# Mixed messages kept in order of position, distances over 128 rows, and another order of work at the seam between two batches

**Profiler page.** One profiled execution on the slowest core, in us unless ns is written; L12 is line 12 of the kernel. 1 busy time (PEld: TensorE's weight loads), 2 busy tenths in 40 slices (PEclk: granted clock), 3 DMA queues, 4 the chain that ended last, 5 costly groups with the idle time before them and its releaser, 6 DMA issues.

```text
span 3073.3 us, 55139 instructions
## 1 busy us (share of the span) xinstructions
PE 2940.6 (96%) x21584; PEld 1397.4 (45%) x21584; DVE 1594.9 (52%) x3549; ACT 1024.5 (33%) x1963; POOL 620.1 (20%) x574
## 2 busy tenths in 40 slices
PE   6879999999999999999999999999999999999998
PEld 5753443625345362534536253453625436262542
DVE  3565462835547273554727356472645638264452
ACT  2552332524233252423325242332514234152421
POOL 1031220403122040311204031120402113030210
PEclk6988887969888797988989788897978889797887
DMA  5420020202002020200202020020201102020100
GB/s 188 121 74 24 30 68 7 84 7 69 31 13 85 7 85 7 70 28 9 91 7 84 7 67 32 7 91 7 85 7 58 40 8 84 14 77 14 42 29 21
DMA packets 110802, 144.30 MB, mean 47 GB/s; under 512 B 9657, under 2 KB 75577, under 8 KB 110522
## 3 DMA queue, kind: packets, MB, share of 16 engines
q1 hardware_dynamic: 107019, 137.72, 13.9%
q10 hardware_dynamic: 3504, 2.79, 0.4%
HBM read 118.78 MB, written 21.70 MB: 46 GB/s over the span
## 4 chain that ended last, share of the span: by engine, by line
issue 62%; PE 18%; POOL 15%; DVE 1%; ACT 1%; DMA 1%; POOLq 0%; SPq 0%; DVEq 0%; ACTq 0%
PE ps L1902 9%; POOL a_lo L1063 9%; PE ps L1841 2%; POOL m_lo L1056 2%; PE ps L1828 2%; POOL a_hi L1069 2%; POOL spectrum L1049 2%; POOL rstd L1039 1%; PE ps L674 1%; PE ps L719 1%; DMA w_raw<-in_weights 1%; PE ps L1751 1%; PE ps L1813 0%; PE ps L749 0%; PE ps L775 0%
## 5 line engine op out<-in xcount | busy, mean ns | idle before, releaser
L1063 POOL TENSOR_TENSOR a_lo<-E,a_hi 128x512 f16<-128x512 f32 x256 | 337.4, 1318 | 372.4 <-ACT a_hi L1144 372.3
L1841 PE MATMUL ps<-spectrum,wf_hi 128*128 128x65 f16 x7936 | 399.8, 193 | 0.0
L1841 PEld LDWEIGHTS ps<-spectrum,wf_hi 128*128 128x128 f16 x7936 | 379.0, 97 | 43.6 <-issue 20.6
L1841 PE MATMUL ps<-spectrum,wf_lo 128*128 128x65 f16 x3968 | 384.4, 193 | 0.0
L1841 PEld LDWEIGHTS ps<-spectrum,wf_lo 128*128 128x128 f16 x3968 | 361.3, 97 | 15.1
L1902 PE MATMUL ps<-E,w_hi 128*128 128x512 f16 x384 | 357.0, 1040 | 0.0
L1353 DVE SCALAR_TENSOR_TENSOR a_lo<-tr,a_lo 128x512 f32<-128x512 f32 x64 | 42.9, 691 | 543.7 <-ACT tr L1190 543.7
L1359 DVE SCALAR_TENSOR_TENSOR a_lo<-ps,a_lo 128x512 f32<-128x512 f32 x64 | 42.8, 689 | 507.8 <-PE ps L1902 507.8
L1902 PE MATMUL ps<-xc,w_hi 128*128 128x512 f16 x768 | 306.0, 514 | 0.0
L1408 DVE SCALAR_TENSOR_TENSOR E<-E,adj 128x512 f32<-128x512 f32 x256 | 220.3, 866 | 111.5 <-DMA adj<-in_adj_t 55.5
L1069 POOL TENSOR_TENSOR a_hi<-h_hi,a_lo 128x512 f32<-128x512 f16 x64 | 74.0, 1167 | 1008.2 <-ACT a_lo L1205 1008.2
(11 more groups left out here) (221 smaller groups left out, 4834.5 us busy)
## 6 DMA issues: line engine op xcount, KB each, us to landing
adj<-in_adj_t SPq DMA_DIRECT2D x256, 256.0 KB, 2.6
xrow<-in_x SPq DMA_DIRECT2D x16, 896.0 KB
tr<-in_x SPq DMA_DIRECT2D x32, 256.0 KB, 2.7
out<-c2f SPq DMA_DIRECT2D x32, 256.0 KB, 2.5
out<-tr SPq DMA_DIRECT2D x32, 256.0 KB, 2.9
w_raw<-in_weights SPq DMA_DIRECT2D x34, 128.0 KB, 3.6
turned_taps_d<-turned_taps SPq DMA_DIRECT2D x17, 256.0 KB, 3.7
tap_units<-turned_taps_d SPq DMA_DIRECT2D x9, 476.0 KB
```

Of the source, the lines that this page charges most:

```text
L1063: nc.gpsimd.tensor_tensor(a_lo[:, j % T], E[:, j % E_RING], a_hi[:, j % T], ALU.subtract).then_inc(pool_alo, 1)
L1841: ins = nc.tensor.matmul(dst, wt[:, w, m * P:(m + 1) * P], data[:, v, 0:WINDOWS], start=(n == 0), stop=(n == count - 1))
```

**Timings so far.**

- three runs: 3075.31 us (3061.26 to 3080.02)
- the profiled execution: 3075.15 us, span 3073.3 us
- mean granted TensorE clock: 0.84
- TensorE busy (matmuls): 2940.6 us, 96%
- VectorE busy: 1594.9 us, 52%
- ScalarE busy: 1024.5 us, 33%
- GpSimd busy: 620.1 us, 20%
- one batch, from its windows (1088.7 us) to the next ones (1265.1 us): 176 us

**Task.**

```python
def _L1_gnn_ref(x, ...):                      # layer 1; layer 0 is a small GCN on the first 25 nodes
    xc = transpose(x)                            # (16, 256, 1024)
    h = relu(bn1(conv1d(xc, conv1_w)))           # width 1
    h = bn2(conv1d(h, conv2_w, pad=8))           # width 17
    x_conv = transpose(relu(h + xc))
    s = x @ w_se.T + b_se                        # 3 columns
    dist = sq[:, :, None] + sq[:, None, :] - 2.0 * einsum('bnd,bmd->bnm', s, s)
    A = exp(-dist) * adj
    msg = relu(x @ w_msg.T + b_msg)
    x_nmp = einsum('bnm,bmd->bnd', A, msg)
    gi = concat([x_conv, x_nmp]) @ w_ih.T + b_ih
    gh = x @ w_hh.T + b_hh
    r = sigmoid(gi_r + gh_r)
    z = sigmoid(gi_z + gh_z)
    n = tanh(gi_n + r * gh_n)
    return (1 - z) * n + z * x

h = relu(layernorm(x)); x = x + _L0_gnn_ref(h, adj, ...)
h = relu(layernorm(x)); x = x + _L1_gnn_ref(h, adj, ...)
```

**Modification.** The mixed messages are written through `by_rest`, which puts column 256r + n at position 4n + r, and the gates read them contiguously. The distances take all 128 rows of the stacks: the left stack is 128 columns wide with zeros behind the 24, and the right one is read 128 columns wide. The ring of E shrinks from four to three. At the seam the order on TensorE becomes windows, messages, the finished rows of the batch before, two groups of products, stacks, distances; the message passing begins three groups later. VectorE, ScalarE and GpSimd follow that order: the last gate piece of the batch before goes between the window pieces, messages and embedding come behind them, and the weighings come later among the transform's steps.

```diff
@@ -80,7 +80,7 @@
-    E_RING = 4
+    E_RING = 3
@@ -824,8 +824,10 @@
-        RS = sb("RS", [P, T, STACK], BF16)
-        LS = sb("LS", [P, T, STACK], BF16)
...
+        RSF = sb("RS", [P, (T - 1) * STACK + P], BF16)
+        RS = RSF[:, 0:T * STACK].rearrange("p (t s) -> p t s", s=STACK)
+        LS = sb("LS", [P, T, P], BF16)
@@ -852,9 +854,9 @@
-        def in_order(row, h):
...
-            return row.rearrange("p (r n) -> p n r", r=FOUR)[:, h * P:(h + 1) * P, :]
+        def by_rest(row, h):
...
+            return row.rearrange("p (n r) -> p r n", r=FOUR)[:, 2 * h:2 * h + 2, :]
@@ -934,7 +936,7 @@
-        BANK_OUT = (0, 1, 4, 5)
+        BANK_OUT = (6, 7, 2, 3)
@@ -943,6 +945,9 @@
+        LAG = 3
+        PASS = 6
@@ -1057,6 +1062,7 @@
+                message_low(b)
@@ -1068,15 +1074,12 @@
-                if not last:
-                    message_low(b + 1)
...
-            for buf in (RS, LS):
+            for buf in (RSF, LS):
...
-            message_low(0)
@@ -1123,11 +1126,7 @@
-                wait(act, pe_in, 4 * b)
-                for i, dst in enumerate((RT, LT)):
-                    act.wait_ge(pe_stack, 2 * b + i + 1)
-                    nc.scalar.activation(dst[0:STACK], ps[0:STACK, BANK_STACK[i], :].bitcast(BF16), ACT.Copy).then_inc(act_stack, 1)
...
+                message(b)
@@ -1151,15 +1150,23 @@
+                copied(0)
+                wait(act, pe_in, 4 * b)
+                for i, dst in enumerate((RT, LT)):
+                    act.wait_ge(pe_stack, 2 * b + i + 1)
+                    nc.scalar.activation(dst[:], ps[:, BANK_STACK[i], :].bitcast(BF16), ACT.Copy).then_inc(act_stack, 1)
                 exponential(0)
                 exponential(1)
-                for s in range(2 * SPECIAL + 1):
-                    high(s)
+                for s in range(2, 2 * SPECIAL + 1):
                     if s % 2 == 0:
                         copied(s // 2)
-                    if s + 2 < PIECES:
-                        exponential(s + 2)
-                high(PIECES - 1)
+                    if s >= LAG:
+                        high(s - LAG)
+                        exponential(s - LAG + 2)
+                for j in range(2 * SPECIAL + 1 - LAG, PIECES):
+                    high(j)
+                    if j + 2 < PIECES:
+                        exponential(j + 2)
@@ -1169,7 +1176,7 @@
-                        nc.scalar.activation(n_hi[d][:, h * HALF:(h + 1) * HALF], ps[:, BANK_NMP[h][d], :], ACT.Copy,
+                        nc.scalar.activation(by_rest(n_hi[d], h), ps[:, BANK_NMP[h][d], :].rearrange("p (r n) -> p r n", r=2), ACT.Copy,
@@ -1237,15 +1244,12 @@
-                if not last:
-                    message(b + 1)
...
-            message(0)
@@ -1565,55 +1569,65 @@
-                        cut = slice(h * HALF, (h + 1) * HALF)
-                        nc.vector.scalar_tensor_tensor(n_lo[d][:, cut], ps[:, BANK_NMP[h][d], :],
-                                                       1.0 / ASCALE, n_hi[d][:, cut], ALU.mult, ALU.subtract).then_inc(n_done, 1)
+                        nc.vector.scalar_tensor_tensor(by_rest(n_lo[d], h), ps[:, BANK_NMP[h][d], :].rearrange("p (r n) -> p r n", r=2),
+                                                       1.0 / ASCALE, by_rest(n_hi[d], h), ALU.mult, ALU.subtract).then_inc(n_done, 1)
...
+                    if not first(b):
+                        if j == 1:
+                            gate_low(b - 1, 1 - p, 1, 1)
+                        if j == 2:
+                            gate_mix(b - 1, 1, 1)
+                        if j == 3:
+                            gate_result(b - 1, 1, 1)
+                for t in range(T):
+                    message(b, t)
+                embedding(b)
...
+                unit(0)
...
-                weigh(2)
-                unit(0)
-                weigh(3)
-                weigh(4)
...
-                weigh(5)
...
-                weigh(6)
+                weigh(2)
+                weigh(3)
...
-                weigh(7)
-                weigh(8)
+                weigh(4)
+                weigh(5)
...
-                weigh(9)
+                weigh(6)
...
-                weigh(10)
+                weigh(7)
...
-                weigh(11)
+                weigh(8)
...
-                weigh(12)
+                weigh(9)
...
-                weigh(13)
+                weigh(10)
...
-                weigh(14)
+                weigh(11)
...
+                turned(6)
+                weigh(12)
+                turned(7)
+                weigh(13)
+                ends()
+                weigh(14)
+                even_points()
...
-                turned(6)
-                turned(7)
-                ends()
-                even_points()
@@ -1666,21 +1680,6 @@
-                if not last:
-                    message(b + 1, 0)
-                    message(b + 1, 1)
-                    message(b + 1, 2)
-                gate_low(b, p, 1, 1)
-                if not last:
-                    message(b + 1, 3)
-                gate_mix(b, 1, 1)
-                if not last:
-                    message(b + 1, 4)
-                gate_result(b, 1, 1)
-                if not last:
-                    for t in range(5, T):
-                        message(b + 1, t)
-                    embedding(b + 1)
@@ -1695,10 +1694,10 @@
-            for t in range(T):
-                message(0, t)
-            embedding(0)
...
+            gate_low(B - 1, 1, 1, 1)
+            gate_mix(B - 1, 1, 1)
+            gate_result(B - 1, 1, 1)
@@ -1728,9 +1727,9 @@
+                if not final:
+                    pe.wait_ge(x_done, CHUNKS * (b + 2))
...
-                    if k == 2 and not final:
-                        pe.wait_ge(act_stack, 2 * (b + 2))
@@ -1797,9 +1796,10 @@
-                    for i, src in enumerate((RS, LS)):
+                    for i in range(2):
...
-                            ins = nc.tensor.transpose(ps[0:STACK, BANK_STACK[i], :].bitcast(BF16)[:, t * P:(t + 1) * P], src[:, t], eye_b[:])
+                            src = LS[:, t] if i else RSF[:, t * STACK:t * STACK + P]
+                            ins = nc.tensor.transpose(ps[:, BANK_STACK[i], :].bitcast(BF16)[:, t * P:(t + 1) * P], src, eye_b[:])
@@ -1808,9 +1808,10 @@
+                        wait(pe, out_done, 4 * b - 2)
...
-                    nc.tensor.matmul(ps[:, BANK_DIST[j % 2], :], LT[0:STACK, t * P:(t + 1) * P], RT[0:STACK, h * HALF:(h + 1) * HALF],
+                    nc.tensor.matmul(ps[:, BANK_DIST[j % 2], :], LT[:, t * P:(t + 1) * P], RT[:, h * HALF:(h + 1) * HALF],
@@ -1818,7 +1819,6 @@
-                        wait(pe, out_done, 4 * b)
@@ -1855,8 +1855,10 @@
                         pe.wait_ge(x_done, CHUNKS * (b + 1))
-                        wait(pe, out_done, 4 * b - 2)
-                    elif n >= 2:
+                        pe.wait_ge(msg_f, T * (b + 1))
+                    elif n == 1:
+                        wait(pe, out_done, 4 * b)
+                    else:
                         pe.wait_ge(inv, at_step(b, f"d{n - 2}"))
@@ -1878,19 +1880,24 @@
-                stacks()
+                messages(b, p)
...
-                distances(0)
-                distances(1)
...
-                    if s + 2 < PIECES:
-                        distances(s + 2)
-                    if 3 <= s < 3 + T:
-                        passing(s - 3)
-                for t in range(T):
-                    passing(T + t)
+                    if s == LAG - 2:
+                        stacks()
+                    if s == LAG - 1:
+                        distances(0)
+                        distances(1)
+                    if s >= LAG:
+                        distances(s - LAG + 2)
+                    if s >= PASS:
+                        passing(s - PASS)
+                for j in range(2 * SPECIAL + 1 - PASS, PIECES):
+                    if j + PASS - LAG + 2 < PIECES:
+                        distances(j + PASS - LAG + 2)
+                    passing(j)
@@ -1910,12 +1917,9 @@
-                def ordered(off, k, hi, lo):
-                    return (off, k, lambda h: in_order(hi, h), lambda h: in_order(lo, h))
...
-                from_n = [ordered(OFF_IH, C + k, n_hi[k], n_lo[k]) for k in range(C)]
+                from_n = [operand(OFF_IH, C + k, n_hi[k], n_lo[k]) for k in range(C)]
@@ -1969,8 +1973,6 @@
-                if not last:
-                    messages(b + 1, 1 - p)
@@ -1978,7 +1980,6 @@
-            messages(0, 0)
```

**Estimate beforehand.** TensorE, busy 96% of the span, was taken to bound the kernel. Gains of 54 us x 16 = 860 us and 128 us returned gave 3075 - 860 + 128 = 2343 us, taken as 2330, range 2250 to 2410.

**After the run.** New time over old: 0.7169, so faster.

The kernel after takes 2201.39 us in the median (2197.54 to 2202.67), against 3068.93 us before; the ratio is 0.7169 with an interval of 0.7141 to 0.7197.

The account below looks back on a forecast made before the run.

Parts of the forecast that it names:

- what it let come back: At the seam and behind the passing: 8 us per batch returned, 128 us in all, as VectorE is no longer hidden.
- one part that it gave no worth: Distance matmuls with 128 rows: said to cost nothing, as a matmul's time goes by its columns; no gain counted.
- The matmuls themselves: Gate matmuls on the mixed messages: 72 per batch save 0.65 us each with a contiguous operand, 46.8 us per batch.
- every fourth position: Gate matmuls: they were said to read every fourth position of the mixed messages, starting 0.86 us apart against 0.21 for contiguous.
- the rival that the operands' tiles are what costs: Gate matmuls: the 0.86 us spacing is the operands' and stays; with the seam's cost 3200 us; chance of slower 0.015.
- The clock: Contiguous matmuls caught at granted clock 0.50 start 0.43 us apart; 35 to 40 per batch, another 7 us gained.
- What comes back, at the seam: At the seam the gate's remainder and the messages' chain stand before the first product: some 5 us lost per batch.
- What comes back, behind the passing: After VectorE's last convolution piece: three more weighings of 0.7 us behind the fifth transform unit, 3 us lost per batch.
- of the same size as before: ScalarE and VectorE pay for the interleaving with strided writes, said to be the same size as before.
- The distances over 128 rows: Distance matmuls: 128 rows were said to cost nothing, as a matmul's time goes by its columns.

**Why the prediction was wrong in size.**

The main cause of the measured outcome is that the gates now read the mixed messages contiguously, in place of neighbours 256 elements apart. Changed alone in the kernel before, this took it from 3064.1 to 2212.4 us; undone alone in the changed kernel, it brought back 3020.9 us. The forecast named this cause. It said 2330 us (2250 to 2410), and 2201.4 came out: what failed is what it let come back, above all at the seam, and one part that it gave no worth.

**The matmuls themselves.** The forecast took 46.8 us per batch, 749 in all, off the gate matmuls, from starts 0.86 us apart to 0.21. They now start 0.215 us apart, which makes 1152 x 0.65 = 749 us less a few. This step was right in its size. It spoke of every fourth position; in memory the neighbours lay 256 elements apart, and that distance was tested by itself, against the rival that the operands' tiles are what costs. In kernels that leave the columns in the permuted order, four runs of 128 contiguous elements of the same tiles start 0.21 us apart (2185.1 us), and a step of four elements 0.45 us apart (2443.4 us against 2201.4). The Trainium skill, page SBUF — State Buffer, section on the DMA port swizzle (Door 1), note on cachelines, says that consecutive accesses to one 16-byte line run at full bandwidth and need at least two hits per line; a step of 4 float16 elements has two. Here that step doubled the time, and the measurement decides.

**The clock.** The forecast added 112 us for contiguous matmuls caught at half clock behind the old ones. Two groups of the kernel before, behind the last matmul on the mixed messages, show them: four matmuls take 1.68 us, 0.42 us each.

```profile
1191.39 1.89 PE L1902 MATMUL ps<-xc,w_hi 128*128 128x512 f16 x4
1193.07 1.06 PE L1902 MATMUL ps<-xc,w_lo 128*128 128x512 f16 x2
```

The mean granted clock rose from 0.84 to 0.973, and fell to 0.836 with the old reading put back alone, so the reading is shown as the cause of the low clock. Its size is what is left of the sum: the span fell by 877.6 us; 749 are the spacing, 50 the distance matmuls (below), and 52 went into longer waits, which leaves 877.6 - 749 - 50 + 52, some 130 us. The trace agrees: 655 of the 2304 contiguous gate matmuls of the kernel before (41 per batch, where 35 to 40 were forecast) start at a granted clock of 0.50, none in the kernel after, and all 2304 together took 631 us and now take 501. The term was a little small, also by its own count: 35 to 40 matmuls x 0.22 us are 8 us per batch and not 7.

**What comes back, at the seam.** This is the step that failed. The forecast let 5 us per batch, 80 in all, be lost there, because the gate's remainder and the messages' chain now stand before the first product. It added these to the old wait, and they replace it. In the kernel before, VectorE worked at the embedding of the next batch until 1270.9 us; the windows' results had to wait for it, and TensorE stood still for 3.2 us until 1271.65. With the messages' matmuls behind the windows, the embedding comes later too. The windows' wait for VectorE fell from 41.1 us to 15.8, and the wait of the finished rows for the stacks (15.0 us) went; new are 20.0 us at the products and 8.1 at the stacks. All waits at the windows, the finished rows, the stacks, the first distances and the products add up to 79 us in the kernel before and 62 after, so 17 us were won where 80 were to be lost. With the distance matmuls back at 24 rows, the new order with its smaller ring took 2230.8 us, against 2212.4 for the kernel before with contiguous messages: 18 us in all, seam and passing together, some 1 us per batch, and not 8.

**What comes back, behind the passing.** 3 us per batch, 48 in all, were to be lost to weighings that come later (three of 0.7 us are 2.1). The waits there are 20.7 us for the low part of the adjacency and 11.0 us for the last convolution piece, 2 us per batch. The larger wait was another: 39.5 us for the low part of the mixed messages, which makes 71 us in all (2 in the kernel before). The forecast took the interleaved writes for free, "of the same size as before". They take 1.30 us on ScalarE and 1.29 on VectorE in place of 0.59 and 0.68. With plain writes, and reading in four runs, the changed kernel took 2163.2 us, 38 us less; the same exchange in the old order was worth 27 us (2212.4 against 2185.1). In all, TensorE's idle time grew by 52 us where 128 were forecast: the forecast had the seam 97 us too dear and the passing 21 too cheap, so part of the first error was hidden by the second.

**The distances over 128 rows.** The forecast said that they cost nothing, and gave them nothing. With 24 rows put back alone, the changed kernel took 2230.8 us, 29 us more. A matmul's time does go by its columns (0.38 us in both), but the weights of a 24-row matmul, and those of the 128-row matmul behind it, did not load ahead, which spreads the starts by 0.2 us each time. The Trainium skill, page TensorE: Matmul & The Clock Gate, section Part 2 (what happens when you issue a matmul), says that a weight load is pulled ahead of matmuls in flight when the row groups don't conflict or when it goes to the background buffer. The trace agrees as far as it shows the weights of 128-row matmuls loading while the matmul before still runs (a load at 978.70 for a matmul at 978.91). Why the loads beside a 24-row matmul don't run ahead is left open.

Summed up: 2343 us from the forecast's own terms, less 76 of waits that didn't come (128 less 52), less 50 of the distances, less 20 of the clock, is 2197.

**What to carry to other kernels.**

Judge a matmul by the distance between starts, and compare groups of the same shape: a moving operand whose neighbours lie apart showed here as 0.86 us beside 0.21, and cost more than a quarter of the kernel. Contiguous runs are enough; the whole row needn't be contiguous, so look for a read pattern with long runs before moving the stride into the writes, which cost 38 us here. Price a strided write by its own measured time: it took twice the plain one. When a chain is moved to where the engine already waits, ask whether it replaces the old wait before adding the two; here it replaced it.

**What was not expected of the hardware.**

- A step of 4 float16 elements in the moving operand doubled a matmul's spacing (0.45 us against 0.215); 256 elements made it four times as long (0.86), both where the granted clock was 0.50 and where it was 1.00.
- The granted clock fell to 0.50 in a stretch in which TensorE had no gap between matmuls but read far neighbours; with the step of 4 elements the mean clock was 0.974.
- Writes of float16 with a step of 4 elements took 1.30 us on ScalarE against 0.59 and 1.29 us on VectorE against 0.68, for 128x512 pieces; VectorE's piece also reads one source at that step.
- A 24-row matmul of 512 columns between 128-row matmuls cost 0.2 us more than one of 128 rows: its weights and the next ones did not load ahead.
- A wait of 2.5 us ahead of contiguous gate matmuls was followed by a stretch at a granted clock of 0.51.
